# A transformer block with routed experts: other table and padding key loads, own orders for first, full and last steps, and unread products in the first image

## The diff under test

The relative tables are loaded in 16 loads of 16 partitions, not in four that each read four copies of the source. The key bias is loaded once, into a small tile, and the padding keys are built at full width by ScalarE and VectorE in `staged_b` and copied to `ks_a` by four DMA transfers; before, four loads spread the bias over `pad_keys`, VectorE split it and ScalarE copied it into `ks_a`. These small loads are issued ahead of the tables. The constant rows of `ks_b` move to the loads of the MLP weights. TensorE gets 10 products before the first transposes and 16 after the first values, whose result nobody reads. Each engine's one order `step` becomes three: `ramp` for the steps 0 and 1, `step` for 2 to 7, `drain` for 8; `last` is reordered too.

```diff
-        def run(step):
+        def run(ramp, step, drain):
             for s in range(B + 1):
-                step(image(s, 0), image(s, 1), image(s, 2), image(s, 3))
+                now = ramp if s < 2 else step if s < B else drain
+                now(image(s, 0), image(s, 1), image(s, 2), image(s, 3))
...
-        rel_loads = tuple((dst[s:s + SLOT], four(a["rel_tables"][s:s + HD, at])) for dst, at in (
-            (rel_raw, slice(0, 24)), (rel_rest, slice(24, 2 * WS))) for s in (0, SLOT))
+        rel_loads = tuple((dst[s + r:s + r + HD], a["rel_tables"][s:s + HD, at]) for dst, at in (
+            (rel_raw, slice(0, 24)), (rel_rest, slice(24, 2 * WS))) for s in (0, SLOT) for r in range(0, SLOT, HD))
-                     (v_bias, a["v_bias"]),
-                     *((pad_keys[r:r + REL:2, :].rearrange("p (h e) -> p h e", e=2),
-                        a["k_bias"].rearrange("(h c) e -> c h e", c=HD)) for r in (0, 1, SLOT, SLOT + 1)))
+                     (pad_bias[:, :], a["k_bias"].rearrange("(h d) e -> d h e", d=HD)), (v_bias, a["v_bias"]))
-                     *each_slot(ks_a, slot_rows, KEYS), *each_slot(ks_b, slot_rows, TOK))
+                     *each_slot(ks_a, slot_rows, KEYS))
-        mlp_loads = (*by_packs(w_out_a, a["w_out_a"]), ...
+        mlp_loads = (*each_slot(ks_b, slot_rows, TOK), *by_packs(w_out_a, a["w_out_a"]), ...
...
 # SyncE: mid_loads now ahead of rel_loads, without a wait for `fixed`
+            def pad_rows(i):
+                if i == 0:
+                    sp.wait_ge(pad_set, 2)
+                    for part in range(2):
+                        for r in (0, SLOT):
+                            sp.dma_start(ks_a[r + part:r + 2 * HD:2, :, TOK:KEYS].bitcast(F32),
+                                         staged_b[:, 2 + 2 * part:4 + 2 * part, 0:WIN]).then_inc(rows_in, 16)
             def key_rows(i):
                 if i == 0:
                     sp.wait_ge(rows_set, 1)
                     sp.wait_ge(rows_clear, 1)
-                    sp.wait_ge(rel_set, 4)
...
 # ScalarE
-            def pad_columns(i):
+            def pads_high(i):
                 if i == 0:
+                    ac.wait_ge(mid_in, MID_IN)
+                    ac.activation(staged_b[:, 2:4, 0:WIN].bitcast(F32R), pad_bias[:, :].unsqueeze(2).to_broadcast(
+                        [DC, 2, WIN]), ACT.Copy, scale=SCALE_A).then_inc(pad_set, 1)
...
 # VectorE
-            def pads(i):
+            def pads_low(i):
                 if i == 0:
+                    dv.wait_ge(pad_set, 1)
+                    dv.scalar_tensor_tensor(out=staged_b[:, 4:6, 0:WIN].bitcast(F32R), in0=pad_bias[:, :].unsqueeze(
+                        2).to_broadcast([DC, 2, WIN]), scalar=SCALE_A, in1=staged_b[:, 2:4, 0:WIN], op0=ALU.mult,
+                                            op1=ALU.subtract).then_inc(pad_set, 1)
...
 # TensorE
+            def fill(products):
+                def go(i):
+                    if i == 0:
+                        pe.wait_ge(fill_set, 1)
+                        for n in range(products):
+                            pe.matmul(BANK_C[:, 0].rearrange("p (a k) -> p a k", a=4), ident16[:, :],
+                                      ident16[:, :].unsqueeze(1).to_broadcast([P, 4, P]), start=True, stop=True)
+                return go
...
+            def ramp(a, b, c, d):      # step 0 has a alone
+                max_a(0..2)(b); fill(10)(a); transpose_a(a); max_a(3..5)(b); q_a(a); row_a(b); k_a(a); v_a_main(a)
+                attend_a(0..5)(b); v_a_out(a); fill(16)(a); attend_a(6)(b); rel_rows(0)(a); output_a(b)
+                rel_rows(1..3)(a); rel_columns(0..2)(a); transpose_m(b); rel_columns(3)(a); fc1(0..2)(b); fc2(b)
```

More of the change, by code:

```diff
@@ L379, in _ @@
                 sp.dma_start(dst, src).then_inc(first_in, 16)
+            for dst, src in mid_loads:
+                sp.dma_start(dst, src).then_inc(mid_in, 16)
             for dst, src in rel_loads:
@@ L511, in tokens_in @@
                 sp.dma_start(t2_all[:, :, :], t2_dram).then_inc(t2_in, 16)
+            def ramp(a, b, c, d):
+                for i in b:
+                    row_a(i)
+                for i in a:
+                    queries_in_a(i)
+                for i in b:
+                    late_weights(i)
+                    route_weights(i)
+                for i in a:
+                    keys_in_a(i)
+                    pad_rows(i)
+                    key_rows(i)
+                for i in b:
+                    next_x(i)
+                for i in a:
+                    mlp_weights(i)
             def step(a, b, c, d):
@@ L519, in step, with drain @@
                     keys_in_b(i)
-                for i in b:
-                    expert_weights(0)(i)
                 for i in a:
                     queries_in_a(i)
-                for i in b:
+                for i in c:
+                    row_b(i)
+                    clear_row_b(i)
+                for i in a:
+                    keys_in_a(i)
+                for i in b:
+                    next_x(i)
+                for i in c:
+                    store_t2(i)
+                    spare_tile(i)
+            def drain(a, b, c, d):
+                for i in c:
+                    queries_in_b(i)
+                    keys_in_b(i)
+                for i in b:
+                    row_a(i)
+                    expert_weights(0)(i)
                     expert_weights(1)(i)
@@ L565, in last @@
                     tile_rows(t)
-            run(step)
+            run(ramp, step, drain)
             last(range(B - 1, B), range(B - 2, B - 1), range(B - 1, B))
@@ L683, in tile_out, with ramp @@
                     in_=y_out[t % 2][:, :], in_offset=None).then_inc(y_sent[t % 2], 16)
+            def ramp(a, b, c, d):
+                for i in a:
+                    rstds("a")(i)
+                for i in b:
+                    clear_c(i)
+                for i in a:
+                    to_windows(i)
+                    clear_a(i)
+                for i in b:
+                    add_b2(i)
+                    rstds("m")(i)
             def step(a, b, c, d):
@@ L692, in step @@
                     to_windows(i)
+                for i in d:
+                    seen_now(i)
                 for i in b:
-                    clear_c(i)
                     add_b2(i)
@@ L711, in last @@
                 for i in d:
+                    twins(i)
+                    seen_now(i)
+                for i in b:
+                    add_b2(i)
+                    rstds("m")(i)
+                for i in d:
+                    scatter(i)
+                for i in c:
+                    rstds("g")(i)
+            def last(c, d, e):
+                for i in c:
+                    rstds("b")(i)
+                for i in d:
+                    twins(i)
                     seen_now(i)
@@ L937, in tile_b2, with ramp, step @@
                               scale=tile_x[t % RING][:, GATE:GATE + 1]).then_inc(b2_sb, 1)
-            def step(a, b, c, d):
+            def ramp(a, b, c, d):
                 for i in a:
                     weights_set_a(i)
+                    channels_a(i)
+                for i in b:
+                    row_a(i)
+                for i in a:
+                    queries_a(i)
+                for i in b:
+                    exp_a(0)(i)
+                for i in a:
+                    keys_a(i)
+                for i in b:
+                    exp_a(1)(i)
+                    exp_a(2)(i)
+                for i in a:
+                    pads_high(i)
+                    pad_values(i)
+                    tables_high(i)
+                for i in b:
+                    exp_a(3)(i)
+                    exp_a(4)(i)
+                    exp_a(5)(i)
+                for i in a:
+                    values_a(i)
+                    rel_rows(0)(i)
+                    rel_rows(1)(i)
+                    rel_rows(2)(i)
+                    rel_rows(3)(i)
+                for i in b:
+                    channels_m(i)
+                    gelu(0)(i)
+                    gelu(1)(i)
+                    gelu(2)(i)
+                for i in a:
+                    split(i)
+            def step(a, b, c, d):
                 for i in c:
@@ L953, in step @@
                     row_a(i)
+                for i in c:
+                    keys_b(i)
                 for i in a:
                     queries_a(i)
-                for i in b:
-                    exp_a(0)(i)
                 for i in c:
@@ L990, in step, with drain @@
                 for i in c:
+                    exp_b(3)(i)
+                    exp_b(4)(i)
+                    exp_b(5)(i)
+                for i in b:
+                    channels_m(i)
+                    gelu(0)(i)
+                for i in a:
+                    split(i)
+                for i in b:
+                    gelu(1)(i)
+                    gelu(2)(i)
+                for i in c:
+                    channels_g(i)
+            def drain(a, b, c, d):
```

(314 more changed lines are left out.)

191 lines of the change are left out of this document (49 added, 142 removed).

## What the kernel has to compute

```python
# layer A: windows of 14x14 over a padded 28x28 map, 12 heads of 16
qkv = win.reshape(Bn, N, D) @ qkv_w + qkv_b          # padding tokens get the bias alone
attn = einsum('bqc,bkc->bqk', q * scale, k)
rel_h = einsum('bhwc,hkc->bhwk', r_q, Rh)            # Rh, Rw: relative position tables
rel_w = einsum('bhwc,wkc->bhwk', r_q, Rw)
attn = softmax(attn + rel_h[..., :, None] + rel_w[..., None, :])
x = shortcut + proj(attn @ v);  x = x + mlp(norm(x))
# layer B: causal attention, then top-2 of 8 experts
t = t + attn_B(norm(t));  t = t + sum_e combine[:, e] * expert_e(norm(t))
```

## Where the time went without the edit

| what | value |
|---|---|
| time, median of 3 runs | 825.97 us (816.98 to 826.22) |
| time of the profiled execution, its span | 831.82 us, 830.0 us |
| TensorE (PE) busy, mean granted clock | 698.6 us (84%), 0.875 |
| VectorE, ScalarE, GpSimd busy | 416.8, 327.8, 152.7 us |
| the chain that ended last | PE 68%, DVE 12%, DMA 6%, issue 5%, SyncE's queue 4% |
| moved by DMA in the first 66 us | 6.82 MB, mean 103 GB/s |
| PE busy from 0 to 10 us and from 10 to 20 us | 1.91 and 7.46 us |
| PE busy from 120 to 160 us and from 700 to 780 us | 35.08 of 40 and 79.76 of 80 us |

### One profiled run, no edit

How to read it: one execution, slowest core, us unless ns; L and a number is a source line. 1 busy time by engine, 2 the same in 40 slices (tenths; PEclk the granted TensorE clock), 3 DMA queues, 4 the chain that set the end, 5 groups by cost and what they waited for, 6 DMA issues and landing times.

```text
span 830.0 us, 15751 instructions
## 1 busy us (share of the span) xinstructions
PE 698.6 (84%) x5734; PEld 612.0 (74%) x5734; DVE 416.8 (50%) x1077; ACT 327.8 (39%) x734; POOL 152.7 (18%) x251
## 2 busy tenths in 40 slices
PE   4037998998998999898998998886877999999990
PEld 3035876886887877786886886775766999999990
DVE  1046156577577685577578576544253222222213
ACT  2051352553554543362462553342452344444430
POOL 4002001011131230031032030132025112111120
PEclk9555588998999997897999997895897999999995
DMA  3372512502513403221422513685032111111117
GB/s 86 88 149 72 102 34 65 89 22 74 88 38 94 78 25 90 29 76 39 79 78 59 91 37 107 187 255 165 6 106 77 36 40 43 40 45 39 45 33 234
DMA packets 45087, 65.15 MB, mean 78 GB/s; under 512 B 7384, under 2 KB 33915, under 8 KB 44755
## 3 DMA queue, kind: packets, MB, share of 16 engines
q1 hardware_dynamic: 41219, 56.33, 27.8%
q0 software_dynamic: 3792, 7.81, 2.8%
HBM read 25.40 MB, written 11.05 MB: 44 GB/s over the span
## 4 chain that ended last, share of the span: by engine, by line
PE 68%; DVE 12%; DMA 6%; issue 5%; SPq 4%; POOL 3%; ACT 2%; DVEq 0%; ACTq 0%; POOLq 0%
PE ps L1992 9%; PE ps L1640 6%; PE ps L1641 6%; PE ps L1975 6%; PE ps L1976 6%; PE ps L1684 4%; PE ps L1856 4%; PE ps L1751 3%; PE ps L1727 3%; PE ps L1766 3%; DVE max_rows_a L1174 3%; SPq L385 3%; PE ps L1804 2%; PE ps L1897 2%; PE ps L1875 2%
## 5 line engine op out<-in xcount | busy, mean ns | idle before, releaser
L1975 PE MATMUL ps<-rows_t,w_tile 97*128 97x128 f32 x468 | 92.7, 280 | 1.0 <-DVE rows_t L1429 1.0
L1976 PE MATMUL ps<-rows_t,w_tile 96*128 96x128 f32 x468 | 91.8, 278 | 0.0
L1992 PE MATMUL ps<-w_exp,hid_t 128*128 x468 | 87.1, 338 | 2.9 <-issue 1.5
L1992 PEld LDWEIGHTS ps<-w_exp,hid_t 128*128 128x128 f32 x468 | 78.6, 197 | 4.7 <-issue 4.5
L1420 DVE COPY w_tile<-w_exp 96x768 f32 x39 | 21.8, 559 | 109.5 <-PE ps L1976 100.0
L1975 PEld LDWEIGHTS ps<-rows_t,w_tile 97*128 97x128 f32 x468 | 74.4, 195 | 2.2 <-DVE rows_t L1429 2.1
L1976 PEld LDWEIGHTS ps<-rows_t,w_tile 96*128 96x128 f32 x468 | 72.3, 194 | 0.0
L866 ACT ACTIVATE probs_a<-ps 98x392 f32<-98x392 f32 x96 | 47.9, 499 | 59.2 <-PE ps L1754 58.1
L1684 PE MATMUL ps<-s_q,rel_w 128*128 128x96 f32 x256 | 40.9, 305 | 33.9 <-ACT v_a L834 33.6
L1247 DVE TENSOR_REDUCE max_b<-ps 128x3 f32<-128x384 f32 x96 | 49.0, 548 | 32.3 <-PE ps L1875 30.9
L680 POOL DMA_INDIRECT y_dram<-y_out,tile_x x39 | 37.7, 967 | 142.1 <-DVE y_out L1437 138.8
(11 more groups left out here) (248 smaller groups left out, 1596.1 us busy)
## 6 DMA issues: line engine op xcount, KB each, us to landing
w_exp<-in_e_w SPq DMA_DIRECT2D x16, 576.0 KB
s_q<-staged_a SPq DMA_DIRECT2D x64, 96.0 KB, 4.4
ks_a<-staged_a SPq DMA_DIRECT2D x32, 192.0 KB, 3.4
qs_b<-staged_b SPq DMA_DIRECT2D x32, 192.0 KB, 3.0
ks_b<-staged_b SPq DMA_DIRECT2D x32, 192.0 KB, 3.3
tile_x<-xs_dram SPq DMA_DIRECT2D x39, 97.0 KB, 1.9
w_exp<-y_dram SPq DMA_DIRECT2D x8, 384.0 KB, 6.3
x_in<-in_x SPq DMA_DIRECT2D x8, 192.0 KB, 3.3
```

Of the source, the lines that this page charges most:

```text
L1975: pe.matmul(dst, w1_tile[t % 2][:, 0, cols], rows_t[t % 2][:, 0, :], start=True, stop=False)
L1976: ins = pe.matmul(dst, w1_tile[t % 2][0:DC, 1, cols], rows_t[t % 2][0:DC, 1, :], start=False, stop=True)
L1992: ins = pe.matmul(TILE_Y[:, 0:D], hid_t[t % 2][:, f, :], w_exp[:, bass.ds(e, 1), 2 * MLP + f * D:2 * MLP + (f + 1) * D].rearrange("p e d - ...
```

## Forecast, written ahead of the run

The prediction took TensorE to bound the middle of the kernel and to be idle in the first image. From 826 us it took 22 (first image), 4 (clock) and 1 (orders), giving 799 us, range 784 to 816 us.

## Timing with the edit

Faster: a run takes 3.1% less time than it did.

The changed kernel takes 798.78 us (median of 4 runs, 796.92 to 801.36); the kernel before took 826.1 us beside it (816.98 to 827.68). The ratio is 0.9694, with a 95% interval of 0.9618 to 0.9769: faster. Executions of one kernel spread by some per cent with the clock that TensorE is granted: the ratios in this document leave out runs of the slower state, which the medians take in, and the profiled execution of before (span 830.0 us) was a long one, that of after (797.4 us) an ordinary one, so their difference of 32.6 us is larger than the gain.

The account below looks back on a forecast made before the run.

Parts of the forecast that it names:

- the first image holds the gain: First image, where TensorE is idle: tables at 22 to 25 us, table products 24 us earlier, first maxima 22 us earlier.
- the four key-bias loads held the queue by themselves: First image: the lone SyncE queue issues four small key-bias loads for 14.83 us and cannot stage the queries behind them.
- the stretch from table products to maxima keeps its 13.2 us: First image: the old 13.2 us from the table products to the first maximum stays.
- 16 us for the staging at 185 GB/s: First image, after the staged queries: staging some 3 MB at 185 GB/s takes 16 us, so maxima start near 42 us.
- an earlier full clock: TensorE, mostly at half speed from 80 to 120 us: an earlier return to the full clock gains 4 us.
- the new orders are worth about 1 us, plus or minus 8: Full steps and tail: the new orders gain 1 us on average, plus or minus 8 us.
- The strongest way to the other side: Full steps: VectorE or ScalarE holds TensorE 4 us more in each of seven, ending near 832 us; no separate chance given.

## Review

### Why the prediction was right

The main cause of the measured gain is the form of the four table loads. In the kernel before each had four copies as its outermost dimension, and while they ran the DMA engines were busy for about a quarter of their time (share 0.26 from 20 to 30 us), as four of sixteen would be; so the tables landed only at 41.77 us, and the issues behind them on SyncE's queue were slow. The four loads made plain, with nothing else changed but the copies laid out in the source, took the kernel to 795.82 us beside 825.1 us (ratio 0.9703), and moved the first maxima of image 0 from 64.5 to 40.2 us. With the four-copy loads put back into the changed kernel the gain was gone: 824.91 us beside 817.41 us of the kernel before. The Trainium skill, DMA: Bandwidth & Descriptors, section on why a DMA increments its semaphore by 16, says that the number of engines of a load is the largest one up to 16 that divides the slowest dimension of both sides; by it a load led by a dimension of four goes to four engines. The traces agree: from 20 to 30 us the share is 0.26 before, and 1.10 with the four loads of 64 plain rows each (packet times added up, which can pass 1).

Point by point:

- **That the first image holds the gain, and about how much: right.** Forecast were tables at 22 to 25 us, table products 24 us earlier and first maxima 22 us earlier. They came at 23.81 us, 21.7 us earlier (51.27 to 29.59 us) and 20.6 us earlier (64.46 to 43.88 us). All of it lies on the path: 20.6 us of some 824 us is 2.5%, a ratio of 0.975, inside the intervals of both measurements of the change (0.9618 to 0.9769, and 0.9641 to 0.9826).
- **That the four key-bias loads held the queue by themselves: wrong, and harmless for the sum.** The prediction gave their 14.83 us of issues as a cost beside the table loads. With the plain table loads alone the same four issues took 2.57 us instead of 14.83 us. The trace of the kernel before already said so: a 3 KB load ahead of them (the mask rows) had taken 4.01 us to issue, and nothing about key biases explains that. With the plain table loads it took 0.31 us.
- **That the stretch from table products to maxima keeps its 13.2 us: nearly.** It took 14.3 us (29.59 to 43.88 us), since the constant rows of the keys now arrive a microsecond after VectorE is done. The prediction's estimate of 16 us for the staging at 185 GB/s put the maxima near 42 us (from its own 27 us for the staged queries it would be 43); they came at 43.9 us.
- **That an earlier full clock, helped by products whose result nobody reads, is worth 4 us: not shown.** From the first maxima to the end of its MLP, image 0 took 59.7 us in the trace of the kernel before and 53.3 us in that of the changed kernel, which looked like it. A second execution of the same changed kernel took 58.8 us, and without the unread products it took 58.9 us at the same granted clock. In all five traces with the new orders of the first steps, products or not, the clock left 0.50 sooner after the first maxima, within 28 us against 35 us or more. The step that failed is the one from an earlier rise to 4 us saved: in three of the five the clock was back at 0.50 from 70 to 80 us, and the stretch came out only 0.8 to 1.0 us shorter than 59.7 us; in the two others, where the clock rose later and stayed, it was 5.3 and 6.4 us shorter.
- **That the new orders are worth about 1 us, plus or minus 8: about that small, but not a gain.** With the old orders from step 2 on the changed kernel took 792.97 us (ratio to the kernel before 0.9725). With the new orders, but without the unread products, it took 801.9 us on the same chip (0.9836), and the whole change took 798.78 and 800.12 us in two other comparisons; the four plain loads alone, with all the old orders, took 795.82 us beside those 800.12 us. No single one of these is clear of the spread, but all point to a loss of a few microseconds (4.3 to 8.9 us). The new orders shorten the way from the last image's MLP to the first expert result to 48.6 to 49.0 us, from 50.8 us or more. In the full steps they give nothing: 424.0 to 431.3 us with them, 417.8 to 430.6 us with the old ones.

So the sum of 799 us met the measured 798.78 us in part by luck. The 22 us of the first image were real and 1.4 us too large, the 4 us of the clock were not shown, the 1 us of the orders looks like a loss, and the spread of the kernel before (816.98 to 827.68 us) is wider than these small terms. The strongest way to the other side, 4 us of longer waits in each of seven full steps, did not come at that size: these steps took 428.4 us in the first trace of the changed kernel against 430.6 us before, though the changed kernel with the old orders from step 2 on needed only 417.8 us, and the kernel before with 16 plain table loads 421.3 us. Why the full steps are longer with the new orders stays open. Of the 27.3 us between the two medians the first image gave 20.6; the rest is not settled by any run and is of the size of the spread.

### What to carry to other kernels

A low DMA share while a queue's issues take microseconds each was here the sign of a slow load in front (share 0.26, a 3 KB load issued in 4.01 us): look at the transfer issued just before the first issue that takes long, not at those that take long. A broadcast that puts a small repeated dimension outermost can be written as plain loads, or the source laid out with the copies in it; here four plain loads did as much as sixteen, in 2.4 us of queue time instead of the 7.3 us of the changed kernel. A change that bundles many edits is best taken apart by putting one part back: here the form of one group of loads carried the whole gain.

### What the hardware showed that was not expected

- A load that is slow by itself makes the issue of unrelated loads behind it slow: the same 3 KB load took 4.01 us to issue behind the four-copy loads and 0.31 us behind plain ones, and the issues of eight copies of staged queries took 22.77 us and 5.12 us.
- One kernel, the same instructions, first maxima at 43.9 us in both executions: in one the granted clock from 70 to 80 us was 1.00 and image 0's MLP ended 53.3 us after the maxima; in the other it was 0.50, and it took 58.8 us. The Trainium skill, TensorE: Matmul & The Clock Gate, Part 1, says that the moment at which the clock changes varies between runs of one kernel; these two traces agree that it varies (the clock rose from 0.50 between 50 and 60 us in one and between 60 and 70 us in the other), but by far more than the ±500 ns that the section gives for a run of matmuls. So a gain of 5 us read from a single pair of traces of this kernel can be the clock's alone.
